# Reciprocal-root powers in three parts, warming matmuls dealt out in the prologue, and the first two experts' in weights divided in the scan's last chunk

## The edit

Three edits. First, the powers: they come in three parts (`ROUGH`: tiles 0 to 3, 4 to 7, 8 to 15), the first of them ahead of `nega` on GpSimd, the third behind the residuals of chunks 0 and 1; VectorE follows with its statistics, and refines the third part behind the low parts of chunk 0. Second, the warming matmuls between the transposes of chunk 1 and the first spread are 8, then 8 behind `s_log`, `inner(1)`, 6 behind the first `s_high`, 6 behind the second `s_delta`, 5 behind the second `s_high`: 33 in place of 18. Third, the in weights of experts 0 and 1 are divided in the scan's last chunk, which ScalarE now runs outside its loop: one copy behind the decays of each of its first four steps, one subtraction on GpSimd behind the products of steps 0, 1, 2 and 6. For that `win_p` moves to the columns of `stack` that chunks 0 and 1 used, and the experts' tokens `xe_p` to those behind them.

```diff
+ROUGH = (slice(0, TPC), slice(TPC, 2 * TPC), slice(2 * TPC, NT))
+WARM = dict(rows=20, turned=6, rank=8, parts=8, rows2=46, slots=30, columns=34, gathered=4)
-WARM = dict(rows=20, turned=6, rank=8, parts=14, first=4, rows2=46, slots=30, columns=34, gathered=4)
...
-        stack_flat = stack[:].rearrange("p h k t -> p (h k t)")
-        win_p = stack_flat[:, 0:8 * DFF].rearrange("p (b i k f) -> p b i k f", b=2, i=2, k=2)
-        xe_p = stack_flat[:, 8 * DFF:8 * DFF + 4 * CAP].rearrange("p (b i n) -> p b i n", b=2, i=2)
+        win_p = stack[:, :, :, 0:2 * DFF].rearrange("p i k (b f) -> p b i k f", b=2)
+        xe_p = stack[:, :, :, 2 * DFF:2 * DFF + CAP]
...
-            dve.wait_ge(s_x[0], 16)
-            for j in range(TPC):
-                row_stats(j)
+            chunk_stats(0)
             ch.after()
-            row_rstd(slice(0, TPC), range(TPC, 2 * TPC))
+            variances(ROUGH[0])
+            chunk_stats(1)
+            row_rstd(ROUGH[0], 0)
             for j in range(TPC):
                 normalise(j)
-            for j in range(2 * TPC, NT):
-                if j % TPC == 0:
-                    dve.wait_ge(s_x[j // TPC], 16)
-                row_stats(j)
-            ch.after()
-            row_rstd(slice(TPC, NT))
+            variances(ROUGH[1])
+            chunk_stats(2)
+            row_rstd(ROUGH[1], 1)
             for j in range(TPC, 2 * TPC):
                 normalise(j)
+            chunk_stats(3)
+            ch.after()
+            variances(ROUGH[2])
             dve.wait_ge(s_weights, 16)
             positive(0)
...
+            row_rstd(ROUGH[2], 2)
             for j in range(2 * TPC, 3 * TPC):
                 normalise(j)
...
+            def first_weights_high(e, k):
+                if k == 0:
+                    act.wait_ge(s_in_weights[e], 32)
+                    act.wait_ge(s_delta_spread, (e + 1) * NG)
+                    act.wait_ge(s_dx_spread, (e + 1) * NG)
+                a.activation(win_p[:, e, 0, k], win_s[:, e, k], ACT.Copy).then_inc(s_in_high, 1)
...
                     decay(c, vv)
+                    if isinstance(c, int) and c == NC - 1 and vv < 4:
+                        first_weights_high(vv // 2, vv % 2)
...
-            with act.Fori(1, NC) as c:
+            with act.Fori(1, NC - 1) as c:
                 chunk(c, False)
+            chunk(NC - 1, False)
...
+            rough(0)
             pool.wait_ge(s_neg_a, 1)
             g.tensor_scalar(nega[:], nega[:], -1.0, 0.0, ALU.mult, ALU.add).then_inc(s_neg_a, 1)
+            rough(1)
...
             for c in range(NC):
+                if c == 2:
+                    rough(2)
...
                 product(NC - 1, vv)
+                if vv in (0, 1, 2, 6):
+                    e, k = divmod((0, 1, 2, 6).index(vv), 2)
+                    pool.wait_ge(s_in_high, 2 * e + k + 1)
+                    g.tensor_tensor(win_p[:, e, 1, k], win_s[:, e, k], win_p[:, e, 0, k].bitcast(F32),
+                                    ALU.subtract).then_inc(s_in_low, 1)
...
             keep_clock(WARM["parts"])
+            pe.wait_ge(s_log, 1)
+            keep_clock(8)
             inner(1)
-            keep_clock(WARM["first"])
+            pe.wait_ge(s_high, 1)
+            keep_clock(6)
+            pe.wait_ge(s_delta, 2)
+            keep_clock(6)
+            pe.wait_ge(s_high, 2)
+            keep_clock(5)
```

More of the change, by code:

```diff
@@ L452, in row_stats, with variances @@
                 ch.mark(v.bn_stats(stat[:, j, :], xt[:, j, :]))
-            def row_rstd(js, between=()):
-                between = list(between)
-                def link(ins):
-                    n = ch.mark(ins)
-                    if between:
-                        j = between.pop(0)
-                        if j % TPC == 0:
-                            dve.wait_ge(s_x[j // TPC], 16)
-                        row_stats(j)
-                    ch.until(n)
+            def variances(js):
                 for j in range(js.start, js.stop):
@@ L471, in row_rstd @@
                 v.tensor_scalar(ve[:, js], mv[:, js, 1], EPS_LN, None, ALU.add).then_inc(s_var, 1)
-                if between:
-                    dve.wait_ge(s_x[1], 16)
-                    row_stats(between.pop(0))
-                dve.wait_ge(s_rough, 1 + (js.start > 0))
-                link(v.tensor_tensor(rt[:, js], rstd[:, js], rstd[:, js], ALU.mult))
-                link(v.scalar_tensor_tensor(rt[:, js], rt[:, js], -0.5, ve[:, js], ALU.mult, ALU.mult))
-                link(v.scalar_tensor_tensor(rstd[:, js], rt[:, js], 1.5, rstd[:, js], ALU.add, ALU.mult))
-                assert len(between) == 0
+            def row_rstd(js, k):
+                dve.wait_ge(s_rough, k + 1)
+                ch.link(v.tensor_tensor(rt[:, js], rstd[:, js], rstd[:, js], ALU.mult))
+                ch.link(v.scalar_tensor_tensor(rt[:, js], rt[:, js], -0.5, ve[:, js], ALU.mult, ALU.mult))
+                ch.link(v.scalar_tensor_tensor(rstd[:, js], rt[:, js], 1.5, rstd[:, js], ALU.add, ALU.mult))
             def normalise(j):
@@ L502, in b_rows, with chunk_stats @@
                 v.tensor_copy(bbc[:, c * CH:(c + 1) * CH], bank(BB[c])).then_inc(s_b, 1)
-            dve.wait_ge(s_x[0], 16)
-            for j in range(TPC):
-                row_stats(j)
+            def chunk_stats(c):
+                dve.wait_ge(s_x[c], 16)
+                for j in range(TPC * c, TPC * (c + 1)):
+                    row_stats(j)
+            chunk_stats(0)
             ch.after()
-            row_rstd(slice(0, TPC), range(TPC, 2 * TPC))
+            variances(ROUGH[0])
+            chunk_stats(1)
+            row_rstd(ROUGH[0], 0)
             for j in range(TPC):
                 normalise(j)
-            for j in range(2 * TPC, NT):
-                if j % TPC == 0:
-                    dve.wait_ge(s_x[j // TPC], 16)
-                row_stats(j)
-            ch.after()
-            row_rstd(slice(TPC, NT))
+            variances(ROUGH[1])
+            chunk_stats(2)
+            row_rstd(ROUGH[1], 1)
             for j in range(TPC, 2 * TPC):
                 normalise(j)
+            chunk_stats(3)
+            ch.after()
+            variances(ROUGH[2])
             dve.wait_ge(s_weights, 16)
@@ L1053, in _ @@
             act.wait_ge(s_dx_spread, NC * NG)
-            for e in range(2):
-                act.wait_ge(s_in_weights[e], 32)
-                for k in range(2):
-                    a.activation(win_p[:, e, 0, k], win_s[:, e, k], ACT.Copy).then_inc(s_in_high, 1)
             act.wait_ge(s_fullest, 1)
@@ L1138, in _, with rough @@
             g.memset(base[:, 0:1], 0).then_inc(s_pool_consts, 1)
+            def rough(k):
+                pool.wait_ge(s_var, k + 1)
+                g.tensor_tensor(rstd[:, ROUGH[k]], ve[:, ROUGH[k]], half[:, ROUGH[k]], ALU.pow).then_inc(s_rough, 1)
+            rough(0)
             pool.wait_ge(s_neg_a, 1)
             g.tensor_scalar(nega[:], nega[:], -1.0, 0.0, ALU.mult, ALU.add).then_inc(s_neg_a, 1)
-            for k, js in enumerate((slice(0, TPC), slice(TPC, NT))):
-                pool.wait_ge(s_var, k + 1)
-                g.tensor_tensor(rstd[:, js], ve[:, js], half[:, js], ALU.pow).then_inc(s_rough, 1)
+            rough(1)
             pool.wait_ge(s_skip, 16)
@@ L1215, in _ @@
             rough2(NC - 1)
-            for e in range(2):
-                for k in range(2):
-                    pool.wait_ge(s_in_high, 2 * e + k + 1)
-                    g.tensor_tensor(win_p[:, e, 1, k], win_s[:, e, k], win_p[:, e, 0, k].bitcast(F32),
-                                    ALU.subtract).then_inc(s_in_low, 1)
             def gather(e):
```

## The computation

```python
x = x + scan(layernorm(x))         # xp = x Wx^T; delta = softplus(xp[:64] Wdt^T + b); B, C = xp[64:80], xp[80:96]
                                   # h = h * exp(delta * A) + (x * delta) B; y = sum_n h C; + x * D   (16 states per channel)
x = x + experts(layernorm(x))      # softmax router, top 2 of 8; per expert at most 640 of the 4096 places, the
                                   # heaviest first; (pre * silu(gate)) @ W2^T; weighed and added back per token
```

## Where the time went without the edit

| | before |
|---|---|
| median of 3 runs | 331.68 us (331.42 to 332.87) |
| the profiled execution, whole | 332.46 us |
| its span, first to last instruction | 330.6 us |
| mean granted clock of TensorE | 0.917 |
| busy: PE, DVE, POOL, ACT | 264.2, 263.3, 192.4, 131.3 us |

### One profiled run, no edit

One profiled execution on the slowest core, in us unless ns is written; L12 is line 12 of the kernel. 1 busy time (PEld: TensorE's weight loads), 2 busy tenths in 40 slices (PEclk: granted clock), 3 DMA queues, 4 the chain that ended last, 5 costly groups with the idle time before them and its releaser, 6 DMA issues.

```text
span 330.6 us, 4799 instructions
## 1 busy us (share of the span) xinstructions
PE 264.2 (80%) x1432; PEld 188.6 (57%) x1432; DVE 263.3 (80%) x618; ACT 131.3 (40%) x270; POOL 192.4 (58%) x152
## 2 busy tenths in 40 slices
PE   5789999649749977976697258689999999999820
PEld 3335444225326433543446136579999999999810
DVE  1699599999999999999999889684887887555333
ACT  3175796305433443343311300143553554654410
POOL 1454926599747664656572502777567777772640
PEclk9996799759998997999899659999999999999985
DMA  8005002526940001000100200224243343320168
GB/s 233 8 1 127 0 2 66 125 45 153 284 167 21 0 0 31 0 0 0 32 0 0 86 12 8 51 48 122 73 127 101 100 145 93 108 80 26 45 187 230
DMA packets 23958, 24.28 MB, mean 73 GB/s; under 512 B 2752, under 2 KB 17408, under 8 KB 23936
## 3 DMA queue, kind: packets, MB, share of 16 engines
q1 hardware_dynamic: 18752, 17.53, 18.9%
q0 software_dynamic: 2560, 5.25, 6.1%
q10 hardware_dynamic: 2624, 1.24, 1.4%
HBM read 13.00 MB, written 6.82 MB: 60 GB/s over the span
## 4 chain that ended last, share of the span: by engine, by line
PE 44%; DVE 24%; issue 11%; POOL 8%; ACT 5%; DMA 5%; DVEq 1%; ACTq 1%; POOLq 0%; SPq 0%
PE psum L1544 11%; DVE ring L550 6%; PE psum L1523 5%; PE psum L1525 5%; PE psum L1524 5%; POOL ring L1177 5%; DVE psum L540 4%; PE psum L1370 3%; PE psum L1332 3%; PE psum L1286 2%; DMA small<-in_small 1%; PE psum L1276 1%; POOL parts L1162 1%; PE psum L1497 1%; DMA ring<-pairs 1%
## 5 line engine op out<-in xcount | busy, mean ns | idle before, releaser
L1177 POOL TENSOR_TENSOR ring<-ring,cbc 128x1024 f32<-128x1024 f32 x31 | 73.1, 2361 | 43.7 <-DVE ring L550 42.4
L1332 PE MATMUL psum<-stack,sel_r 128*128 (+1 forms) x120 | 50.8, 522 | 25.1 <-DVE ring L550 23.1
L1370 PE MATMUL psum<-ring,cst 128*128 128x512 f32 x128 | 66.4, 647 | 0.9 <-POOL ring L1177 0.9
L550 DVE TENSOR_TENSOR_SCAN ring<-ring,psum 128x1024 f32<-128x1024 f32 x25 | 57.1, 2285 | 1.6
L1231 POOL DMA_INDIRECT ring<-rows,gid x40 | 38.8, 971 | 31.3 <-issue 24.8
L982 ACT ACTIVATE ring<-psum,nega 128x510 f32<-128x510 f32 x64 | 40.4, 680 | 36.7 <-PE psum L1332 34.8
L1332 PEld LDWEIGHTS psum<-stack,sel_r 128*128 128x128 f32 x120 | 22.1, 201 | 51.2 <-DVE ring L550 23.5
L1241 POOL DMA_INDIRECT pairs<-ring,sid x40 | 40.1, 1004 | 18.8 <-issue 15.4
L859 DVE TENSOR_TENSOR ring<-psum,ring 128x320 f32<-128x320 f32 x64 | 31.3, 491 | 21.9 <-ACT ring L1088 17.0
L1088 ACT ACTIVATE ring<-psum 128x320 f32<-128x320 f32 x64 | 27.9, 437 | 38.0 <-PE psum L1525 38.0
L1523 PE MATMUL psum<-stack 128*128 128x320 f32 x128 | 40.9, 319 | 0.5 <-ACT ring L1088 0.5
(11 more groups left out here) (187 smaller groups left out, 357.1 us busy)
## 6 DMA issues: line engine op xcount, KB each, us to landing
stack<-parts SPq DMA_DIRECT2D x16, 256.0 KB, 3.8
pairs<-zero SPq DMA_DIRECT2D x1, 2048.0 KB, 12.3
win_s<-in_wg SPq DMA_DIRECT2D x8, 256.0 KB, 3.2
win_s<-in_w SPq DMA_DIRECT2D x8, 256.0 KB, 3.9
w_s<-in_w SPq DMA_DIRECT2D x8, 256.0 KB, 2.8
ring<-pairs SPq DMA_DIRECT2D x6, 256.0 KB, 4.1
xt<-in_x SPq DMA_DIRECT2D x4, 256.0 KB, 4.4
rows<-xn SPq DMA_DIRECT2D x4, 256.0 KB, 2.3
```

The source lines that it names most:

```text
L550: v.tensor_tensor_scan(hh[:, s].rearrange("p a b -> p (a b)"), da[:, s].rearrange("p a b -> p (a b)"), inputs.rearrange("p a b -> p (a b)" ...
L1177: g.tensor_tensor(hc[:, s], hh[:, s], cb, ALU.mult).then_inc(s_product, 1)
L1332: ins = mm(bank(to), sel, stack[:, half, kind, bass.ts(c, CH)], start=True, stop=True)
L1370: ins = mm(bank(YB), wred[:, o:o + D], hc[:, s, k, :], start=(grp == 0), stop=(grp == NG - 1))
```

## On the chip

Run time went down by 2.5%.

The changed kernel takes 323.87 us (median of 4 runs, 323.6 to 324.27) where the kernel before, timed beside it, takes 332.2 (331.42 to 332.87): a ratio of 0.975 (95% interval 0.972 to 0.978). The forecast was 324.6, in a range from 321.5 to 327.8. The profiled execution took 323.6 us (its span is 321.8), 8.86 us less than the profiled one of before (332.46), where the sum had 7.1.

A forecast was written before the change was run, and what follows sets the result against it. It took waits along one prologue chain through all engines, TensorE's lower clock in chunk 0, and VectorE's routing chain as bounds; 2.4 + 1.5 + 3.6 - 0.4 = 7.1 us off gave 324.6 us, range 321.5 to 327.8.

The forecast's parts named there:

- The first power ahead of nega: Prologue: the power starts near 5.7 and the transposes at 8.0 in place of 10.04, a gain of 2.0 us.
- From the log to the first spread: Prologue: the first spread follows the end of softplus's log by 3.95 us, so it gains what the log gains.
- (c): Prologue: another wait on the way to the log replaces the old one; only the weights count, 328.5 us; chance 0.08.
- the first term: Prologue: the log ends 2.4 us sooner (2.0 to 3.9), 2.0 from the power and 0.4 from TensorE's clock.
- The warming matmuls cost nothing: Before the first spread: seventeen matmuls fill TensorE's idle 1.30 us exactly; at the lower clock 1.7 us worse.
- rival (b): Chunk 0: the clock falls again at the first spreads and nothing is gained there, 326.1 us; chance 0.14.
- Rival (e): Chunk 0: TensorE stays at the lower clock throughout, up to 19.7 us more, 346 at full price; chance 0.03.
- Chunk 0: At the higher clock the scan of step 2 starts after GpSimd's second product, gaining 1.5 us (0 to 3.3).
- Rival (a): Chunk 0: both VectorE waits are gained, 3.3 us in place of 1.5, giving 322.8 us; chance 0.14.
- The weights: Routing: six VectorE instructions take 1.34 us in place of 4.92, a gain of 3.58 us.
- The fourth subtraction: Last chunk: it delays the last product's halves and the choice beside them, costing 0.4 us (0 to 1.23).
- Rival (d): Prologue: the third power keeps VectorE's two-input instructions out near delta, up to 2 x 1.04 us lost, 326.7; chance 0.05.

The follow-up runs named there:

- run 4: The changed kernel with nega ahead of the first power again; median 325.13 us, 0.978 of the kernel before.
- run 1: The kernel before with only the weights of experts 0 and 1 divided in the scan's last chunk; 0.987 of the kernel before.
- run 3: The kernel before with only the warming matmuls changed (8, 8 behind s_log, then 6, 6 and 5); 0.995 of the kernel before.
- run 10: The changed kernel with 3, 3 and 2 warming matmuls ahead of the first spread in place of 6, 6 and 5; median 324.09 us, 0.974 of the kernel before.
- run 2: The kernel before with only the powers in three parts, the first ahead of nega; 0.989 of the kernel before.
- run 7: The changed kernel with GpSimd's first product ahead of the residual of chunk 3; median 327.95 us, 0.986 of the kernel before.
- run 11: The changed kernel with the fourth subtraction of the weights behind the fourth product, not the seventh; median 324.19 us, 0.973 of the kernel before.
- run 6: The changed kernel with GpSimd's residuals of chunks 0 and 1 later and 3, 3 and 2 warming matmuls ahead of the first spread; median 325.38 us, 0.980.
- run 9: The changed kernel with only chunk 0's residual later and 3, 3 and 2 warming matmuls ahead of the first spread; median 323.02 us, 0.970.
- run 8: The changed kernel with residuals of chunks 0 and 1 later, first product ahead of chunk 3's residual, 3, 3 and 2 warming matmuls; median 327.26 us, 0.986.
- run 5: The changed kernel with GpSimd's residuals of chunks 0 and 1 later, third power behind the first residual; median 325.57 us, 0.980 of the kernel before.

## Review

### Why the prediction was right, point by point

**The first power ahead of nega.** Right in place and size: 5.74 and 8.06 against 5.7 and 8.0. Run 4 puts 1.9 us of span on it, near the 2.0 of the sum, and 1.3 by the medians.

**The step that failed: from the log to the first spread.** The prediction took the chain through the log for the only one and put 2.4 us on it (2.0 to 3.9). The log itself gained 4.69, outside these bounds, because in the profile of before the matmuls took the longer time up to the eight at 14.39, which they don't always do (runs 1 and 3). And the first spread follows the log by 5.07 us, not 3.95, because delta waits for VectorE. What the change really shortens is VectorE's chain, from delta at 20.4 to 20.8 in the three programs with the old powers to 17.8, 3.0 us by the two profiles. It had been looked at only as a rival, (c), and there with no row of its own: VectorE's statistics ahead of softplus's maximum do end last, as (c) feared, only 3 us sooner than the old chain did. Behind delta, the product of line 497 took 1.57 us before, beside a residual, and takes 0.69 now; the warming matmuls hold back some 0.4 of what that gives. So the first term was mis-sized by 1.2 us at the first spread (3.57 against 2.4), and its mechanism was the neighbour's. That 3.57 lies inside the bounds of 2.0 and 3.9 is luck: they were worked out for the other chain.

**The warming matmuls cost nothing.** Not quite: seventeen keep the first spread back by 0.2 us against eight (20.90 in run 10, though its delta is 0.12 later) and by 0.4 against four (20.72 in run 2). At the lower level they cost more, as the prediction said: 1.09 us in run 3. What they buy is the clock, and there the prediction's doubt, rival (b), is what run 2 shows without them: 0.50 for 13.60 us. Rival (e), the lower level through all of chunk 0, appears in no run.

**Chunk 0.** Predicted 1.5 with the scan of step 2 behind the second product; measured 4.96 - 3.57 = 1.39, with the scan ending 2.15 us after the product. Run 7 confirms the cause. Rival (a) needed that wait to go.

**The weights.** Predicted 3.58 in the routing; measured 9.09 - 5.51 = 3.58. The scans of the last chunk keep their length, and the three products in a row are late by nothing that a later milestone shows.

**The fourth subtraction.** Predicted to cost 0.4; from the last scan to the six instructions the kernel gained 5.51 - 5.13 = 0.38 instead, and run 11 without it gains nothing there. The delay of the halves was foreseen (0.14, from 5.13 to 4.99), but not that an instruction of VectorE which stood behind them would now get ahead.

**Rival (d), the power holds the port,** falls: the power of eight columns runs from 16.68 to 18.33, and line 482, with two inputs in SBUF, starts inside it, at 17.77, and takes 0.68 us. With the rule of the Trainium skill, SBUF — State Buffer, "Who interferes with whom", that a VectorE instruction with two SBUF inputs contends with a GpSimd instruction that reads SBUF, the rows of residuals, products and scans shown here agree (4.26 us for the scan behind two products); this power doesn't, as far as the profile's spans of GpSimd, which are rough, can tell. No semaphore stands behind these waits: the engines do not wait for each other by semaphores alone.

The sum was 7.1 and the profiled difference 8.86. The 1.76 between them are 1.17 from the first spread, 0.78 from the fourth subtraction (0.38 gained, 0.4 expected as a cost) and 0.17 in the scan behind step 2, which no run explains, less 0.11 in chunk 0 and 0.25 in small amounts, nearly all of it past the routing.

### What to carry to other kernels

Where several engines meet at one instruction, read the arrival of each of them, not only the last in one profile: here two chains ended within a tenth of a us, and a part of one of them moved by up to 2.9 us between executions, while delta moved by 0.4. A gain at the head of a stage counts only if what stands behind it moves along: run 6 started chunk 0 2.07 us sooner and kept 0.06, because GpSimd's residuals then met other VectorE instructions. Where two engines share a port, an edit of the order is judged by what each instruction runs beside afterwards.

### What the runs showed of the hardware that was not expected

Normalising a tile, one tensor read from SBUF and one written, waits for GpSimd as well: four of them took 1.09 us alone, 2.00 beside a part of a residual (run 9), 3.12 beside a product (run 7), 4.05 beside three instructions of residuals (run 6) and 6.09 with a product in addition (run 8). The Trainium skill, SBUF — State Buffer, "Who interferes with whom", says that such an instruction can take both of VectorE's port pairs and then contends with GpSimd; the rows agree. A small one pays as much: line 460, on eight columns, took 1.24 us beside a residual and 0.17 in run 5. A power on GpSimd is the exception: VectorE's instructions keep their 0.69 beside it, in run 9, where the power took 2.10 us, as in the changed kernel, where it took 1.65.

Executions of the same prologue had TensorE at its higher level at different times: the eight warming matmuls took 1.89 us in one and 1.05 in the others, and the log ended at 20.74, 19.43 and 17.85. After the idle stretch ahead of the transposes (1.38 to 2.19 us) the granted clock was 0.50 for a while in run 1 (10.3 to 13.7) and in run 4 (10.7 to 14.1), and stayed at 1.00 in run 3. And in the first microseconds the granted clock of a profile can't be relied on: in the one of before it reads 1.00 from the start to 26.6 us, while twenty warming matmuls took 4.45 us at 3.81 and eight took 1.89 at 14.39; in the changed kernel's it reads 1.00 as well for the same 4.45 us, and eight take 1.05 at 10.62.
